# A fused two-layer graph network with experts and attention: attention sums in one bank by three short matmuls, four score and two probe banks, the quotient on GpSimd, a projected neighbour gather, and counts that are handed on

## The chip, the cores and the metric

The kernel runs as one program on one core of a Trainium2 chip. Its time is device time in microseconds, from a run without the profiler: 2309.65 us, the median of three runs (2308.03 to 2310.61). A core has a matrix engine (TensorE; PE in the rows, PEld for its weight loads), VectorE (DVE), ScalarE (ACT), GpSimd (POOL) and SyncE (SP), which each take their own list of instructions in order and meet at semaphores. Matmuls write PSUM, of which a stage here lays out up to eight banks of 128 rows x 512 fp32 numbers.

## The reference, cut to what matters

x is 2048 tokens x 256, adj a symmetric 2048 x 2048 0/1 matrix with a full diagonal. Layer 0 is a graph attention and 8 experts; layer 1, where the change is, is a neighbour mean and a multi-head attention with 16 experts.

```python
x = x + L0_gnn(layernorm(x), adj, W);  x = x + L0_experts(layernorm(x))   # top 2 of 8
# layer 1, neighbours:
X = layernorm(x); A = adj > 0
keep = A & (cumsum(A, axis=1) <= 64)           # the first 64 neighbours of a row
cnt = keep.sum(axis=1)
nb_mean = (keep @ X) / max(cnt, 1)
xj = leaky_relu(nb_mean @ W_nb.T + b_nb);  xi = leaky_relu(X @ W_line.T + b_line)
x = x + xi + where(cnt > 0, xj, 0)
# layer 1, attention over 2048 tokens, 8 heads; inputs are x @ weights, rmsnormed
q, k = [q_c, rope(q_r)], [k_c, rope(k_r)]      # 64 + 32 = 96 numbers a head
o = softmax(q @ k.T / sqrt(96)) @ v            # v: 64 numbers a head
y = o @ w_o + layernorm(x)
x = x + y + shared_expert(rmsnorm(y)) + experts(rmsnorm(y))   # 4 of 16
```

## The kernel before, in words

Products that need fp32 accuracy run as fp16 pairs: a number is a high part and a low part (the residue), and three matmuls (high x high, low x high, high x low; helper `matmul3`, lines 325 to 327) make one product. N = 2048 tokens are T = 16 tiles of P = 128, or G = 4 column groups of GN = 512; D = 256, KD = 2.

*Neighbours of layer 1* (`l1_gnn`). `make_triangle` has GpSimd fill a matrix of ones (`ones16`) and an upper triangle. `keep_first_neighbors` goes over the 16 row chunks c of the transposed adjacency `adjT`. First VectorE copies the diagonal blocks back (L1195). Per chunk VectorE adds the chunk to a running sum of all rows so far (L1204, 2048 columns, two buffers `before`); TensorE makes, for each of four column groups, the running count from the triangle and this chunk plus all-ones and the running sum, in one of eight banks; VectorE multiplies the chunk by "count <= 64" (L1210, the keep products) and adds two rows of the layer-0 experts' output, fetched by GpSimd's indirect DMAs, to x (L1217). Then `normalize_and_turn` ("g1n_") makes layernorm(x), its transposed fp16 pair `xnT` and, for the next stage, a token-major pair `xn_hi`, `xn_lo`; the two weight matrices are turned and split beside it. `neighbor_mean` has TensorE sum kept rows for each of 16 query tiles over 16 chunks, high and low part (L1239, L1240; column 257 is the count), and VectorE divide by the count (L1251 to L1256). `normalize_and_turn` runs a second time ("g1m_") to turn the mean. `gnn_outputs` has TensorE make both projections per tile, and VectorE five kinds of operation on them (L1298 to L1309).

*Attention* (`attention`) is written out as one list per engine. A group is one head and 512 queries (8 x 4 = 32 groups, n); a group has 16 tiles (m, 128 keys x 512 queries), 512 in all. TensorE's list per tile, in this order: three score matmuls of 512 columns (L1605 to L1607) into one of SB = 3 score banks; one probe matmul for the tile LEAD = 24 places ahead (L1615) into the one probe bank, from which VectorE takes the row maxima (L1719); then, for the tile LAG = 5 places back, the sums (L1633, L1635): for each of four blocks of 128 queries, exp's high part times [low part of v, high part of v, one] in 129 columns, and exp's low part times [high part of v, one] in 65 columns. So low-by-high and high-by-high end in different columns of `out`, which takes two banks per group, for two groups. The eight banks are 3 score + 1 probe + 2 x 2 sums.

ScalarE computes exp of a score bank as high part (and, for two tiles of three, a second time in fp32 as `prob`). The residue is GpSimd's for these (L1700, from `prob`), and VectorE's for every third tile, `by_dve`, straight from the score bank (L1750). A score bank is free again after ScalarE's high part, or after VectorE's residue.

At tile FIN = 7 of a group the group before is finished: ScalarE copies the 64 low columns out, VectorE takes the reciprocal of the sum of exp, adds the two parts, and multiplies (L1710, L1711, L1714). At tile TURN = 10 TensorE turns the negated maxima of the next group into a row, in the next score bank (L1620), which VectorE rounds (L1731).

## Time and profile before

| | |
|---|---|
| median of three runs | 2309.65 us (2308.03 to 2310.61) |
| profiled execution: own time / span | 2312.27 us / 2310.5 us |
| mean granted TensorE clock | 0.878 of full speed |
| busy: PE, DVE, ACT, POOL | 77%, 66%, 53%, 20% |
| counting (`keep_`), first copy to last addition | 759.5 to 842.5 us |
| normalisation and weights ("g1n_", "g1w_") | 842.8 to 873.5 us |
| neighbour mean, its turning, both outputs | 873.5 to 991.5 us |
| attention, first score matmul to last quotient | 1228.6 to about 1916 us |

The span is the profiled execution from its first to its last instruction; the 1.8 us beside it lie before and after. A granted clock of 1.00 in a row is TensorE at 2.4 GHz, 0.50 at 1.2 GHz. Times in the rows count from the start of the span. The shown ends of matmuls are modelled, and they overlap; the distance of two starts is read as what one costs.

### The profile page before, as it was taken

How to read it: one execution, taken by the hardware profiler on the slowest of the kernel's cores; microseconds unless marked ns; L12 is line 12 of the kernel's file. 1: busy time of each engine (PE TensorE's matmuls, PEld its weight loads, DVE VectorE, ACT ScalarE, POOL GpSimd, SP SyncE). 2: the span in 40 equal slices, each digit the busy share in tenths (PEclk: the TensorE clock that was granted, in tenths of full speed). 3: DMA queues.
4: the chain of work that ended last, by engine and by line, in shares of the span. 5: the costliest groups of instructions: out<-in, count | busy, mean ns of one | idle time of the engine just before them, and what ended most of it. 6: DMA issues, size and time to landing. Idle time of an engine off the chain costs nothing. (4 is left out here: it accounts for less than half of the span.)

```text
span 2310.5 us, 42910 instructions
## 1 busy us (share of the span) xinstructions
PE 1786.8 (77%) x13881; PEld 1133.5 (49%) x13881; DVE 1529.8 (66%) x3189; ACT 1228.1 (53%) x2333; POOL 463.7 (20%) x421
## 2 busy tenths in 40 slices
PE   4578873488888449724659999999999997399997
PEld 4345552367777118512434555555555556155554
DVE  5546656277777782674777766767776754677886
ACT  3498872156565010113555888888888882244332
POOL 0000000500000320000003555555555560000000
PEclk7699995599999869856888999999999997599999
DMA  8030000555654110010783112001001000000001
GB/s 327 5 105 1 0 1 1 178 188 195 219 191 142 54 36 1 5 34 6 146 166 90 33 48 75 15 26 38 18 22 38 1 2 1 0 1 0 0 0 37
DMA packets 110640, 141.22 MB, mean 61 GB/s; under 512 B 31080, under 2 KB 95664, under 8 KB 106928
## 3 DMA queue, kind: packets, MB, share of 16 engines
q1 hardware_dynamic: 104496, 114.35, 16.4%
q10 hardware_dynamic: 2944, 16.84, 2.7%
q0 software_dynamic: 3072, 8.39, 1.1%
q8 instruction: 72, 1.18, 0.2%
q14 instruction: 56, 0.46, 0.1%
HBM read 104.24 MB, written 35.19 MB: 60 GB/s over the span
## 5 line engine op out<-in xcount | busy, mean ns | idle before, releaser
L1700 POOL TENSOR_TENSOR att_p_lo<-att_prob,att_p_hi 128x512 f16<-128x512 f32 x342 | 394.6, 1155 | 684.4 <-ACT att_p_hi L1684 676.3
L1719 DVE TENSOR_REDUCE att_part<-att_probe 128x1 f32<-128x512 f32 x494 | 341.2, 691 | 185.1 <-PE att_probe L1615 185.1
L1683 ACT ACTIVATE att_prob<-att_score 128x512 f32<-128x512 f32 x342 | 204.4, 598 | 105.7 <-PE att_score L1607 72.2
L1633 PE MATMUL att_out<-a1m_v,att_p_hi 128*128 128x129 f16 x2048 | 246.3, 220 | 0.7 <-POOL att_p_lo L1700 0.6
L1635 PE MATMUL att_out<-a1m_v,att_p_lo 128*128 128x65 f16 x2048 | 231.1, 192 | 0.0
L1605 PE MATMUL att_score<-a1m_qk 97*128 97x512 f16 x512 | 195.6, 382 | 22.2 <-DVE att_p_lo L1750 20.6
L1635 PEld LDWEIGHTS att_out<-a1m_v,att_p_lo 128*128 128x128 f16 x2048 | 183.8, 98 | 56.6
L1615 PE MATMUL att_probe<-a1m_qk 96*128 96x512 f16 x494 | 188.8, 382 | 27.1 <-DVE att_part L1719 26.8
L1684 ACT ACTIVATE att_p_hi<-att_score 128x512 f16<-128x512 f32 x342 | 202.9, 593 | 0.0
L1606 PE MATMUL att_score<-a1m_qk 96*128 96x512 f16 x512 | 194.9, 381 | 0.0
L1607 PE MATMUL att_score<-a1m_qk 96*128 96x512 f16 x512 | 193.6, 378 | 0.0
L1633 PEld LDWEIGHTS att_out<-a1m_v,att_p_hi 128*128 128x128 f16 x2048 | 187.1, 97 | 10.9 <-POOL att_p_lo L1700 1.0
L1057 ACT ACTIVATE e_act<-e_up,e_b 128x256 f32<-128x256 f32 x184 | 75.5, 494 | 119.1 <-PE e_up L327 119.0
L1615 PEld LDWEIGHTS att_probe<-a1m_qk 96*128 96x128 f16 x494 | 47.4, 96 | 165.1 <-DVE att_part L1719 161.0
L1750 DVE TENSOR_TENSOR att_p_lo<-att_score,att_p_hi 128x512 f16<-128x512 f32 x170 | 115.8, 681 | 13.1 <-ACT att_score L1678 13.1
L1677 ACT ACTIVATE att_p_hi<-att_score 128x512 f16<-128x512 f32 x170 | 101.7, 598 | 35.4 <-PE att_score L1607 20.1
L325 PE MATMUL e_up<-m_hT_hi,m_w_hi 128*128 128x512 f16 x272 | 104.1, 383 | 18.5 <-DVE m_w_lo L1968 18.5
L325 PE MATMUL e_up<-e_hT,e_w_hi 128*128 128x256 f16 x368 | 103.0, 280 | 19.1 <-DVE e_w_lo L1081 18.6
L1959 ACT ACTIVATE e_hid_hi<-e_mixed 128x512 f16<-128x512 f32 x68 | 42.8, 629 | 135.9 <-DVE e_mixed L1990 135.9
L1979 DVE SCALAR_TENSOR_TENSOR l_res<-e_down,m_comb,l_res 128x256 f32<-128x256 f32 x272 | 112.3, 477 | 0.0
L326 PE MATMUL e_up<-m_hT_lo,m_w_hi 128*128 128x512 f16 x272 | 104.0, 382 | 0.0
L327 PE MATMUL e_up<-m_hT_hi,m_w_lo 128*128 128x512 f16 x272 | 103.9, 382 | 0.0
(470 smaller groups left out, 4587.3 us busy)
## 6 DMA issues: line engine op xcount, KB each, us to landing
e_raw<-in_L_ffn_W SPq DMA_DIRECT2D x46, 1024.0 KB, 5.9
adj_raw<-in_adj SPq DMA_DIRECT2D x16, 1024.0 KB, 6.6
a1m_qk<-qk_dram ACTq DMA_DIRECT2D x16, 768.0 KB, 8.0
h_slots<-cos_zeros SPq DMA_DIRECT2D x23, 256.0 KB, 3.3
e_rows<-h_slots SPq DMA_DIRECT2D x23, 256.0 KB, 5.1
y_slots<-e_y SPq DMA_DIRECT2D x23, 256.0 KB, 2.2
v_dram<-a1h_V SPq DMA_DIRECT2D x32, 130.0 KB, 6.1
a1m_v<-v_dram ACTq DMA_DIRECT2D x8, 520.0 KB, 9.0
```

The source lines that it names most:

```text
L325: pe.matmul(out, lhsT=a_hi, rhs=b_hi, start=first, stop=False)
L1605: pe.matmul(bank[:, :], lhsT=keys[0:QK + 1, K_HI, cc], rhs=keys[0:QK + 1, Q_HI, gg], start=True, stop=False)
L1606: pe.matmul(bank[:, :], lhsT=keys[0:QK, K_HI, cc], rhs=keys[0:QK, Q_LO, gg], start=False, stop=False)
L1607: pe.matmul(bank[:, :], lhsT=keys[0:QK, K_LO, cc], rhs=keys[0:QK, Q_HI, gg], start=False, stop=True).then_inc(scored, 1)
L1615: pe.matmul(bank[:, :], lhsT=keys[0:QK, Q_HI, t * P:(t + 1) * P], rhs=keys[0:QK, K_HI, gg], start=True, stop=True).then_inc(probed, 1)
L1633: pe.matmul(out[b][:, q, 0:2 * UP + 1], lhsT=p_hi[m % NB][:, qq], rhs=v[h % 2][:, c, 0:2 * UP + 1], start=c == 0 and q % 2 == 0, stop=Fals ...
L1635: last = pe.matmul(out[b][:, q, UP:2 * UP + 1], lhsT=p_lo[m % NB][:, qq], rhs=v[h % 2][:, c, UP:2 * UP + 1], start=False, stop=c == T - 1, ...
L1683: act.activation(prob[i % PB][:, :], bank[:, :], ACT.Exp).then_inc(prob_done, 1)
L1684: act.activation(p_hi[b][:, :], bank[:, :], ACT.Exp).then_inc(hi_done, 1)
L1700: pool.tensor_tensor(p_lo[m % NB][:, :], prob[i % PB][:, :], p_hi[m % NB][:, :], ALU.subtract).then_inc(pool_low, 1)
L1719: dve.tensor_reduce(part[r // T % 2][:, r % T // G, r % G:r % G + 1], bank[:, :], AXF, ALU.max).then_inc(reduced, 1)
L1750: dve.tensor_tensor(p_lo[(m - 1) % NB][:, :], score[place(m - 1) % SB][:, :], p_hi[(m - 1) % NB][:, :], ALU.subtract).then_inc(dve_low, 1)
```

## The change

Attention: the high and low products of v are summed in the same 65 columns, so a block of 128 queries takes three matmuls (65, 64 and 65 columns) and `out` one bank per group. The two freed banks become a fourth score bank and a second probe bank; the probe matmul waits for the reduction of two tiles before. ScalarE copies all 65 columns per block out (`copy_out`); VectorE takes only the reciprocal, two tiles later (FIN + 2); GpSimd multiplies (`divide`, at FIN + 4).

Neighbours: `keep_first_neighbors` is written out without a hardware loop; the counts of a chunk's last row, which ScalarE copies from the bank, go as `carry` into the next chunk's matmul with a matrix whose last row is one (`last_row`), in place of running sum and all-ones. The token-major pair is not made. `project_and_gather` replaces the mean, the second turning and the outputs: all 16 tiles are first multiplied by both weight matrices side by side (512 columns), the neighbour half is split into `y_hi`, `y_lo`, and the kept rows of the projected numbers are then summed per tile; VectorE divides, adds the bias, bends and adds to x.

```diff
...
+            for c in range(T):
+                pe.wait_ge(restored, c + 1)
                 for g in range(G):
                     n = G * c + g
...
+                    if n >= 8:
                         pe.wait_ge(kept, n - 7)
                     gg = slice(g * GN, (g + 1) * GN)
...
-                    pe.matmul(count[b][:, :], lhsT=upper[:, :], rhs=adjT[:, ds(c, 1), gg], start=True, stop=False)
-                    pe.matmul(count[b][:, :], lhsT=ones16[:, :], rhs=before[p % 2][:, gg], start=False, stop=True).then_inc(counted, 1)
...
+                    own = pe.matmul(count[n % 8][:, :], lhsT=upper[:, :], rhs=adjT[:, c, gg], start=True, stop=c == 0)
+                    if c:
+                        pe.wait_ge(carried, n - G + 1)
+                        own = pe.matmul(count[n % 8][:, :], lhsT=last_row[:, :], rhs=carry[g][:, :], start=False, stop=True)
+                    own.then_inc(counted, 1)
+        @block.scalar
+        def _(act):
+            for n in range(G * T):
+                act.wait_ge(counted, n + 1)
+                act.activation(carry[n % G][:, :], count[n % 8][:, :], ACT.Copy).then_inc(carried, 1)
         @block.vector
         def _(dve):
...
-            dve.memset(before[0][:, :], 0.0).then_inc(cleared, 1)
...
-                dve.tensor_tensor(before[1 - p % 2][:, :].unsqueeze(1), before[p % 2][:, :].unsqueeze(1), adjT[:, ds(c, 1), :],
-                                  ALU.add).then_inc(summed, 1)
...
+            for c in range(T):
+                dve.tensor_copy(adjT[:, c, c * P:(c + 1) * P], diag[:, c, :]).then_inc(restored, 1)
+            for c in range(T):
                 for g in range(G):
...
+                    n, gg = G * c + g, slice(g * GN, (g + 1) * GN)
+                    dve.wait_ge(carried, n + 1)
+                    dve.scalar_tensor_tensor(adjT[:, c, gg], count[n % 8][:, :], float(NEIGHBORS), adjT[:, c, gg],
+                                             ALU.is_le, ALU.mult).then_inc(kept, 1)
...
+def project_and_gather(nc, a, x, xnT, W_both, keep, y_hi, y_lo):
...
+            def project(t, p):
                 if past(t, NB):
...
+                    pe.wait_ge(lo_done, t - NB + 1)
+                for k in range(KD):
+                    last = matmul3(pe, prod[p][:, :], xnT[0][:, k, ds(t * P, P)], xnT[1][:, k, ds(t * P, P)],
+                                   W_both[0][:, k, :], W_both[1][:, k, :], k == 0, k == KD - 1)
+                last.then_inc(made, 1)
...
+            def gather(t, p):
+                if past(t, NB):
+                    pe.wait_ge(biased, T + t - NB + 1)
                 for c in range(T):
...
+                    if not past(t, 1):
+                        pe.wait_ge(lo_done, c + 1)
+                    pe.matmul(total[p][:, 0:D + 1], lhsT=keep[:, c, ds(t * P, P)], rhs=y_hi[:, c, 0:D + 1], start=c == 0, stop=False)
+                    last = pe.matmul(total[p][:, 0:D], lhsT=keep[:, c, ds(t * P, P)], rhs=y_lo[:, c, :], start=False, stop=c == T - 1)
                 last.then_inc(summed, 1)
+            each(pe, T, NB, project)
+            each(pe, T, NB, gather)
+        @block.scalar
+        def _(act):
+            def split(t, p):
+                act.wait_ge(made, t + 1)
+                act.activation(y_hi[:, ds(t, 1), 0:D], prod[p][:, D:2 * D].unsqueeze(1), ACT.Copy, scale=UNWS).then_inc(hi_done, 1)
+            each(act, T, NB, split)
...
+            dve.memset(y_hi[:, :, D:D + 1], 1.0)
+            dve.wait_ge(loaded, 32)
+            def bend_and_add(u, t, p, weight):
+                dve.wait_ge(biased, u + 1)
+                dve.scalar_tensor_tensor(leaky[p][:, :], val[p][:, :], 0.01, val[p][:, :], ALU.mult, ALU.max).then_inc(bent, 1)
+                xt = x[:, ds(t, 1), :]
+                dve.wait_ge(bent, u + 1)
+                if weight is None:
+                    dve.tensor_tensor(xt, leaky[p][:, :].unsqueeze(1), xt, ALU.add).then_inc(added, 1)
+                else:
+                    dve.scalar_tensor_tensor(xt, leaky[p][:, :].unsqueeze(1), weight, xt, ALU.mult, ALU.add).then_inc(added, 1)
+            def line(t, p):
+                dve.wait_ge(hi_done, t + 1)
+                dve.scalar_tensor_tensor(val[p][:, :], prod[p][:, 0:D], UNWS, b_line[:, :], ALU.mult, ALU.add).then_inc(biased, 1)
+                dve.scalar_tensor_tensor(y_lo[:, ds(t, 1), :], prod[p][:, D:2 * D].unsqueeze(1), UNWS, y_hi[:, ds(t, 1), 0:D],
+                                         ALU.mult, ALU.subtract).then_inc(lo_done, 1)
+                bend_and_add(t, t, p, None)
+            def neighbors(t, p):
...
+                dve.tensor_scalar(has[p][:, :], total[p][:, D:D + 1], 0.0, None, ALU.is_gt)
...
+                if not past(t, 1):
+                    dve.wait_ge(added, T)
+                dve.scalar_tensor_tensor(val[p][:, :], total[p][:, 0:D], inv[p][:, :], b_nb[:, :], ALU.mult,
+                                         ALU.add).then_inc(biased, 1)
+                bend_and_add(T + t, t, p, has[p][:, :])
+            each(dve, T, NB, line)
+            each(dve, T, NB, neighbors)
...
+            pool.affine_select(out=last_row[:, :], in_=last_row[:, :], compare_op=ALU.is_ge, fill=0.0, base=1 - P,
+                               pattern=[[0, P]], channel_multiplier=1)
...
-        neighbor_mean(nc, adjT, xn_hi, xn_lo, mean, has)
-        normalize_and_turn(nc, "g1m_", ident, mean, D, None, *meanT)
-        gnn_outputs(nc, a, x, xnT, meanT, W_line, W_nb, has)
+            normalize_and_turn(nc, "g1n_", ident, x, D, "layer", *xnT, together=both)
+        project_and_gather(nc, a, x, xnT, W_both, adjT, y_hi, y_lo)
...
-    NB, PB, SB, LAG, FIN, LEAD, TURN = 8, 4, 3, 5, 7, 24, 10
+    NB, PB, SB, LAG, FIN, LEAD, TURN = 8, 4, 4, 5, 7, 24, 10
...
+        total = [s.sb(f"total{i}", [P, TG, UP + 1]) for i in range(2)]
...
+        probe = [s.ps(f"probe{i}", [P, GN]) for i in range(2)]
+        out = [s.ps(f"out{i}", [P, TG, P]) for i in range(2)]
...
+                    pe.wait_ge(copied_out, m // T - 1)
                 for q in range(TG):
                     qq = slice(q * P, (q + 1) * P)
...
+                    sums, hi, lo = out[b][:, q, 0:UP + 1], p_hi[m % NB][:, qq], p_lo[m % NB][:, qq]
+                    v_lo, v_hi_one = v[h % 2][:, c, 0:UP], v[h % 2][:, c, UP:2 * UP + 1]
+                    pe.matmul(sums, lhsT=hi, rhs=v_hi_one, start=c == 0 and q == 0, stop=False, skip_group_check=True)
+                    pe.matmul(out[b][:, q, 0:UP], lhsT=hi, rhs=v_lo, start=False, stop=False, skip_group_check=True)
+                    last = pe.matmul(sums, lhsT=lo, rhs=v_hi_one, start=False, stop=c == T - 1, skip_group_check=True)
                 last.then_inc(weighed, 1)
...
+                    if m >= 2:
+                        pe.wait_ge(reduced, m + LEAD - 1)
+                    look_ahead(m + LEAD, probe[m % 2])
...
+            def copy_out(n):
                 act.wait_ge(weighed, T * (n + 1))
                 if n >= 2:
+                    act.wait_ge(divided, n - 1)
+                act.activation(total[n % 2][:, :, :], out[n % 2][:, :, 0:UP + 1], ACT.Copy).then_inc(copied_out, 1)
...
+            def divide(n):
+                b, g, h = n % 2, n % G, n // G
+                pool.wait_ge(inverted, n + 1)
+                pool.tensor_tensor(heads[:, g * TG:(g + 1) * TG, h * UP:(h + 1) * UP], total[b][:, :, 0:UP],
+                                   inv[b][:, :].unsqueeze(2).to_broadcast([P, TG, UP]), ALU.mult).then_inc(divided, 1)
             for m in range(TILES):
+                if m % T == FIN + 4 and m >= T:
+                    divide(m // T - 1)
...
+                dve.wait_ge(copied_out, n + 1)
                 if n >= 2:
                     dve.wait_ge(divided, n - 1)
-                dve.reciprocal(inv[b][:, :], out[b][:, :, 2 * UP]).then_inc(inverted, 1)
-                dve.tensor_tensor(total[b][:, :, :], out[b][:, :, UP:2 * UP], v_low[b][:, :, :], ALU.add).then_inc(summed, 1)
...
-                dve.tensor_tensor(heads[:, g * TG:(g + 1) * TG, h * UP:(h + 1) * UP], total[b][:, :, :],
-                                  inv[b][:, :].unsqueeze(2).to_broadcast([P, TG, UP]), ALU.mult).then_inc(divided, 1)
+                dve.reciprocal(inv[n % 2][:, :], total[n % 2][:, :, UP]).then_inc(inverted, 1)
...
-                if c == FIN and n:
+                if c == FIN + 2 and n:
                     finish(n - 1)
```

TensorE in the middle of the attention's first heads, before: one tile's scores (bank `att_score0`), probe, and the first of four pairs of sum matmuls; the digits are the buffers' numbers.

```order
L1605 MATMUL att_score0<-a1m_qk1 128x512
L1606 MATMUL att_score0<-a1m_qk1 128x512
L1607 MATMUL att_score0<-a1m_qk1 128x512
L1615 MATMUL att_probe<-a1m_qk0 128x512
L1633 MATMUL att_out0<-a1m_v1,att_p_hi4 128x129
L1635 MATMUL att_out0<-a1m_v1,att_p_lo4 128x65
```

The same place in the changed kernel:

```order
L1588 MATMUL att_score3<-a1m_qk1 128x512
L1589 MATMUL att_score3<-a1m_qk1 128x512
L1590 MATMUL att_score3<-a1m_qk1 128x512
L1598 MATMUL att_probe1<-a1m_qk0 128x512
L1617 MATMUL att_out0<-a1m_v1,att_p_hi4 128x65
L1618 MATMUL att_out0<-a1m_v1,att_p_hi4 128x64
L1619 MATMUL att_out0<-a1m_v1,att_p_lo4 128x65
```

The pair of 129 and 65 columns has become 65, 64 and 65 into the same bank; scores and probes name a fourth score bank and a second probe bank.

VectorE around tiles 7 to 10 of a group, before (`att_part` are row maxima, `att_inv` the reciprocal, `a_heads` the quotients, `att_negated` and `att_rows` the turned row):

```order
L1719 TENSOR_REDUCE att_part<-att_probe 128x1 x2
L1710 RECIPROCAL att_inv<-att_out 128x4
L1711 TENSOR_TENSOR att_total<-att_out,att_v_low 128x256
L1714 TENSOR_TENSOR a_heads<-att_total,att_inv 128x4x64
L1725 TENSOR_REDUCE att_negated<-att_part 128x4
L1719 TENSOR_REDUCE att_part<-att_probe 128x1
L1750 TENSOR_TENSOR att_p_lo<-att_score,att_p_hi 128x512
L1719 TENSOR_REDUCE att_part<-att_probe 128x1 x2
L1731 CAST att_rows<-att_score 4x128
```

The same place in the changed kernel:

```order
L1706 TENSOR_REDUCE att_part<-att_probe 128x1 x2
L1712 TENSOR_REDUCE att_negated<-att_part 128x4
L1706 TENSOR_REDUCE att_part<-att_probe 128x1
L1737 TENSOR_TENSOR att_p_lo<-att_score,att_p_hi 128x512
L1706 TENSOR_REDUCE att_part<-att_probe 128x1
L1702 RECIPROCAL att_inv<-att_total 128x4
L1706 TENSOR_REDUCE att_part<-att_probe 128x1
L1718 CAST att_rows<-att_score 4x128
```

The sum and the quotient are gone from VectorE's list, and the reciprocal, now read from `att_total`, stands two reductions later, behind the residue and just ahead of the row's rounding.

VectorE at the start of the counting, before:

```order
L94 COMPARE_AND_BRANCH
L1197 MEMSET keep_before 128x1024
L1204 TENSOR_TENSOR keep_before<-keep_before,adjT 128x2048
L1210 SCALAR_TENSOR_TENSOR adjT<-keep_count,adjT 128x512 x4
L1217 SCALAR_TENSOR_TENSOR x<-keep_fetched,weights,x 128x256 x2
```

and in the changed kernel:

```order
L874 UNCONDITIONAL_BRANCH
L1192 UNCONDITIONAL_BRANCH
L1195 COPY adjT<-diag 128x128 x16
L1200 SCALAR_TENSOR_TENSOR adjT<-keep_count,adjT 128x512 x4
L1207 SCALAR_TENSOR_TENSOR x<-keep_fetched,weights,x 128x256 x2
```

The clearing and the running sum are gone; per chunk four keep products and two additions to x remain.

## Rows read from the trace of the kernel before

**Rows 1.** The page: span, and busy time of each engine.

```profile
span 2310.5 us, 42910 instructions
...
PE 1786.8 (77%) x13881; PEld 1133.5 (49%) x13881; DVE 1529.8 (66%) x3189; ACT 1228.1 (53%) x2333; POOL 463.7 (20%) x421
```

**Rows 2.** Stretch of groups 1 to 29: us, busy (instructions), PEclk, DMA share, GB/s.

```profile
1249.76:1876.41 626.65, 578.74 (x5603) 329.63 (x5600) 439.56 (x765) 508.80 (x958) 357.20 (x310) 1.00 0.11 31
```

**Rows 3.** TensorE in time: start us, us, engine, line, operation, out<-in, [idle<-releaser].

```profile
1600.36 0.38 PE L1605 MATMUL att_score<-a1m_qk 97*128 97x512 f16 x1
...
1601.01 0.38 PE L1615 MATMUL att_probe<-a1m_qk 96*128 96x512 f16 x1
1601.22 0.22 PE L1633 MATMUL att_out<-a1m_v,att_p_hi 128*128 128x129 f16 x1
...
1601.57 0.38 PE L1605 MATMUL att_score<-a1m_qk 97*128 97x512 f16 x1
```

**Rows 4.** VectorE and TensorE in time, around a group's end.

```profile
1606.28 0.17 DVE L1710 RECIPROCAL att_inv<-att_out 128x4 f32<-128x4 f32 x1
...
1607.52 0.68 DVE L1719 TENSOR_REDUCE att_part<-att_probe 128x1 f32<-128x512 f32 x1
...
1608.26 0.39 PE L1615 MATMUL att_probe<-a1m_qk 96*128 96x512 f16 x1 [1.00 <-DVE att_part L1719]
```

**Rows 5.** TensorE in time, around a turned row.

```profile
1652.43 0.27 PE L1620 MATMUL att_score<-ident,att_negated 128*4 128x128 f32 x1
...
1652.89 0.38 PE L1605 MATMUL att_score<-a1m_qk 97*128 97x512 f16 x1
...
1655.30 0.39 PE L1605 MATMUL att_score<-a1m_qk 97*128 97x512 f16 x1 [1.03 <-DVE att_p_lo L1750]
```

**Rows 6.** Groups of instructions, one weight load: count | busy, mean ns | idle before.

```profile
L1633 PEld LDWEIGHTS att_out<-a1m_v,att_p_hi 128*128 128x128 f16 x2048 | 187.1, 97 | 10.9 <-POOL att_p_lo L1700 1.0
```

**Rows 7.** TensorE in time, router: first and last of 27 matmuls.

```profile
1993.02 0.17 PE L325 MATMUL m1r_logits<-l_Wg_hi,m_hT_hi 128*128 128x16 f16 x1 [1.36 <-PEq L2031]
...
1993.71 0.17 PE L327 MATMUL m1r_logits<-l_Wg_hi,m_hT_lo 128*128 128x16 f16 x1
```

**Rows 8.** VectorE in time, counting stage: first copy, and the last two chunks.

```profile
759.46 1.70 DVE L1195 COPY adjT<-diag 128x128 f16<-128x128 f16 x8 [4.43 <-PEq L1316]
...
834.17 2.49 DVE L1210 SCALAR_TENSOR_TENSOR adjT<-keep_count,adjT 128x512 f32 x4
836.57 0.48 DVE L1217 SCALAR_TENSOR_TENSOR x<-keep_fetched,weights,x 128x256 f32 x1
...
837.60 1.22 DVE L1204 TENSOR_TENSOR keep_before<-keep_before,adjT 128x2048 f16<-128x2048 f16 x1
...
841.35 0.47 DVE L1217 SCALAR_TENSOR_TENSOR x<-keep_fetched,weights,x 128x256 f32 x1
841.98 0.49 DVE L1217 SCALAR_TENSOR_TENSOR x<-keep_fetched,weights,x 128x256 f32 x1 [0.15 <-DVE x L1217]
```

**Rows 9.** Staging instructions of the two normalisations: min/median/max ns, first to last start.

```profile
L269 DVE TENSOR_SCALAR g1n_stage<-x,g1n_mean,g1n_rstd x16: 406/408/414, 850.3 to 868.9; 128x256 f32 x12, 128x256 f32<-128x256 f32 x4
...
L269 DVE TENSOR_SCALAR g0n_stage<-x,g0n_mean,g0n_rstd x16: 404/406/414, 69.1 to 85.3; 128x256 f32 x12, 128x256 f32<-128x256 f32 x4
```

**Rows 10.** TensorE and VectorE in time: first mean matmul, last tiles of both stages.

```profile
873.47 0.37 PE L1239 MATMUL mean_total<-g_xn_hi,adjT 128*128 128x257 f16 x1 [1.67 <-PEq L1342]
...
928.47 0.16 DVE L1251 TENSOR_SCALAR g_has<-mean_total 128x1 f32 x1 [2.45 <-PE mean_total L1240]
...
931.98 0.16 DVE L1251 TENSOR_SCALAR g_has<-mean_total 128x1 f32 x1 [2.46 <-PE mean_total L1240]
...
989.01 0.42 DVE L1298 SCALAR_TENSOR_TENSOR go_val<-go_prod,go_b_line 128x256 f32<-128x256 f32 x1
...
990.34 0.42 DVE L1306 TENSOR_TENSOR x<-go_leaky,x 128x256 f32 x1
990.98 0.48 DVE L1309 SCALAR_TENSOR_TENSOR x<-go_leaky,g_has,x 128x256 f32 x1 [0.22 <-DVE x L1306]
```

More of the change, by code:

```diff
@@ L1156, in keep_first_neighbors @@
         s = Scope(nc, ctx, "keep_")
-        before = [s.sb(f"before{i}", [P, N], F16) for i in range(2)]
+        carry = [s.sb(f"carry{g}", [P, GN], F16) for g in range(G)]
         fetched = [s.sb(f"fetched{i}", [P, D]) for i in range(YB)]
@@ L1220, in _ @@
-            each(dve, T, 4, chunk)
-def neighbor_mean(nc, keep, xn_hi, xn_lo, mean, has):
+                        dve.wait_ge(added, n)
+                    dve.scalar_tensor_tensor(x[:, c, :], fetched[n % YB][:, :], weights[:, k, c:c + 1], x[:, c, :],
+                                             ALU.mult, ALU.add).then_inc(added, 1)
+def project_and_gather(nc, a, x, xnT, W_both, keep, y_hi, y_lo):
     NB = 4
     with ExitStack() as ctx:
-        s = Scope(nc, ctx, "mean_")
-        inv, cnt = [s.sb(f"inv{i}", [P, 1]) for i in range(NB)], [s.sb(f"cnt{i}", [P, 1]) for i in range(NB)]
+        s = Scope(nc, ctx, "go_")
+        b_line, b_nb = s.sb("b_line", [P, D]), s.sb("b_nb", [P, D])
+        val = [s.sb(f"val{i}", [P, D]) for i in range(NB)]
+        leaky = [s.sb(f"leaky{i}", [P, D]) for i in range(NB)]
+        inv, cnt, has = ([s.sb(f"{n}{i}", [P, 1]) for i in range(NB)] for n in ("inv", "cnt", "has"))
+        prod = [s.ps(f"prod{i}", [P, 2 * D]) for i in range(NB)]
@@ L1229, in neighbor_mean, with _ @@
         total = [s.ps(f"total{i}", [P, 512]) for i in range(NB)]
-        summed, counted, inverted, used = (s.sem(n) for n in ("summed", "counted", "inverted", "used"))
+        loaded, made, hi_done, lo_done, summed = (s.sem(n) for n in ("loaded", "made", "hi", "lo", "summed"))
+        biased, bent, added, counted, inverted = (s.sem(n) for n in ("biased", "bent", "added", "counted", "inverted"))
         block = ctx.enter_context(nc.Block())
+        @block.sync
+        def _(sp):
+            for b, src in zip((b_line, b_nb), (a["L1_gnn_b_line"], a["L1_gnn_b_nb"])):
+                sp.dma_start(b[:, :], src.unsqueeze(0).to_broadcast([P, D])).then_inc(loaded, 16)
@@ L1564, in attention @@
         pool_lows = lambda m: m + 1 - (m + 1) // 3
-        early_bank = lambda r: (score + [probe])[r % 4]
         def place(m):
@@ L1701, in _ @@
                                        ALU.subtract).then_inc(pool_low, 1)
+            divide(GROUPS - 1)
         @block.vector
@@ L1737, in _ @@
                     cut(0)
-                reduce(r, early_bank(r))
+                reduce(r, score[r % SB])
                 if r == LEAD - 5:
```

147 lines of the change are left out of this document (23 added, 124 removed).

## The prediction

> **What bounds the kernel now.** I read the page first, then each engine's busy time over the attention stretch, then the order of time inside it, then the stretches of the first three edits. The span is 2310.5 us and no engine fills it: TensorE (PE) is busy 77% [rows 1]. So the bound has to be read stage by stage.
>
> Attention is the longest stage. From group 1 to group 30 (29 groups of 16 tiles) it takes 626.65 us at a granted clock of 1.00, the 2.4 GHz level; PE is busy 578.74, ScalarE 508.80, VectorE 439.56, GpSimd 357.20 [rows 2]. PE is nearest to full, and inside a tile it is full: the score matmul of one tile starts at 1600.36, the probe at 1601.01, the sums at 1601.22, the next tile at 1601.57. Three score matmuls and one probe take 4 x 0.217 = 0.87 us, the eight sum matmuls 0.35, a tile 1.215 [rows 3]. Sixteen such tiles are 19.44 us, but a group takes 626.65 / 29 = 21.61. The missing 2.17 us per group are stops. The reader should see two kinds. At a group's end VectorE runs reciprocal, sum and quotient ahead of the next reduction, from 1606.28 to 1607.52, and the probe matmul, which has one bank, starts 1.00 us late for it [rows 4]. At the row that is turned inside each group (1652.43), the transpose takes a score bank; a later score matmul then waits 1.03 us for the residue that VectorE computes in the bank [rows 5]. The turn itself costs PE 1652.89 - 1652.43 - 0.35 = 0.11 us.
>
> In the layer-1 neighbour stages another engine sets the time. Counting (keep) is a VectorE stage: one chunk takes 841.35 - 836.57 = 4.78 us without a gap, of which 2.40 are the four keep products and 837.60 - 836.57 = 1.03 the two additions to x; the rest, 1.35, is the running sum of 1.22 us with its handover [rows 8]. Then come the normalisation (first to last staging 18.6 us, [rows 9]), and from 873.47 to 991.46 the mean over neighbours (PE, 3.51 us per tile), its transposition, and the output projection (VectorE) [rows 10].
>
> **The change part by part.**
>
> *Sums in one bank by three matmuls.* Per query block 129 + 65 columns become 65 + 64 + 65: the same 194, in three instructions for two. Today a pair takes 0.35 / 4 = 87.4 ns; 194 columns at 2.4 GHz are 80.8, so each matmul costs some 3.3 ns beside its columns. A third adds 3.3 ns, 13 per tile: 6.8 us over 512 tiles. What the trace does not show is a run of loads each hidden by only 64 columns. From below: 0, since the columns are the same. From above: every short matmul takes the mean of today's eight, 43.7 ns, so 12 x 43.7 = 0.52 us per tile, 90 us in all. The nearest row decides: 27 matmuls of 16 columns, each with a 128x128 load of its own, start 0.69 / 26 = 26.5 ns apart [rows 7]; a load thus fits behind 64 columns (27 ns). I take 6.8 us. A tile becomes 1.228.
>
> *Probe and score banks.* The score matmuls wait for the bank of four places ago instead of three, the probe for the reduction of two tiles ago. Each gives one tile, 1.2 us, to a producer that is late by 1.00 or 1.03 us at the matmul [rows 4, 5]. The two stops should go.
>
> *Reciprocal alone on VectorE.* ScalarE copies 260 instead of 256 elements per row: nothing. VectorE loses the sum and the quotient, 1.2 us down to one op of 0.17 [rows 4], which stands two reductions later, when the copy has long landed. The quotient goes to GpSimd, 32 times 256 elements. GpSimd's residues of 512 elements take 357.20 / 310 = 1.15 us [rows 2]; so 0.58 to 1.15 us each, hidden: GpSimd is idle 43% of this stretch, and the residue of a tile is summed only five tiles on. If that cover failed it would cost up to 32 x 1.15 = 37 us.
>
> Sum: a group becomes 16 x 1.228 + 0.11 = 19.76; 29 groups 573.0, a gain of 53.6. The last groups add about 1 (one more stop at a group's end). Attention: -54. If only the stop at the group's end went, and half of the rest stayed, it would be some -29.
>
> *Counting.* The running sum (1.35 per chunk) goes; TensorE gets the count so far through a copy by ScalarE. VectorE's chunk is then 2.40 + 1.03 = 3.43. Today the stage takes 759.46 to 842.47, 83.0 us. Then: 16 copies at 1.70 / 8 = 0.21 us, 3.4, and 16 x 3.43 = 54.9, so 58.3; a second triangle on GpSimd ahead adds about 0.3. The hidden chain: a product waits for ScalarE's copy, that for the matmul, that for the copy one chunk before. ScalarE needs 4 x 508.80 / 958 = 2.1 us per chunk (its mean operation of 512 columns in [rows 2]), PE 8 x 0.217 at 2.4 GHz and 3.4 at 1.2; both stay within 3.43, with eight banks to run ahead. Best case -24.4; worst, if the chain of matmul and copy ran one column group after the other at an estimated 1.3 us (two matmuls at 1.2 GHz 0.87, or one 0.43, a copy 0.53, handovers), 5.2 us per chunk: 83.2 + 3.7 - 83.0, about +4. I take -24. The indirect loads of rows keep their lead of two chunks, now 6.9 us; today VectorE waits for none of them [rows 8], and I cost them at nothing.
>
> *Normalisation.* Without the token copies it is the stage of layer 0: 16.2 us from first to last staging instead of 18.6 [rows 9]. -2.5.
>
> *Projection before the gather.* The mean's own transposition goes, and one of two passes. Start: six matmuls of 512 columns, 2.6 us at 1.2 GHz, and ScalarE's high part, or the load of the biases: 3.5 us. Per tile VectorE has four ops: three at 0.33 (four ops stand in 990.34 - 989.01 = 1.33) and one that waits for the op before it, 0.64 (990.98 - 990.34): 1.64 us, 26.2 for 16 [rows 10]. PE needs 6 x 0.217 = 1.3, hidden at 2.4 GHz. The gather's first tile ends with the last low part, some 0.7 before that: 873.47 + 3.5 + 26.2 - 0.7 = 902.5. Fifteen more tiles at 931.98 - 928.47 = 3.51 give 955.1, the last tile's VectorE ops 2.3 more: 957.4 instead of 991.46. -34. Bounds: -39 (no op waits for another) and -19 (PE at 1.2 GHz throughout: 2.6 per tile).
>
> Total: -54 - 24 - 2.5 - 34 = -114.5. The profiled execution took 2312.3 us, 1.8 of them around its span; it becomes 2197.8. The median of the three runs is 2309.65, 2.6 lower: **2195**.
>
> **The rivals.**
>
> *The short matmuls are paced by their weight loads (slower).* Each load stands in the trace at 97 ns [rows 6]. If 12 per tile ran end to end, the sums took 1.16 us instead of 0.36: 512 x 0.80 = +410, 2605 us. It decides from the point where 12 x 512 longer matmuls eat the gain: 114.5 / 6144 = 18.6 ns each, so at 49 ns per short matmul. Against it: eight loads pass in 0.35 us today [rows 3], and 27 in 0.69 [rows 7]. The Trainium skill states such a rule (TensorE: Matmul & The Clock Gate, section "Back-to-back issue gap"): in streams of load and matmul, about 81 ns per matmul at 128 columns. As an estimate by that page, 12 x 81 ns would be 0.97 us, +312 us, about 2507. The trace does not agree: 44 ns each.
>
> *The turn's stop stays.* The 1.03 us at the turn is nearly a whole tile, and the residue on VectorE waits behind two other ops there; if half of that stop stays (0.85 us per group x 30), 2220.
>
> *Counting is bound by the handover.* PE at 1.2 GHz needs 3.4 us per chunk, as much as VectorE, and each matmul waits for a copy. If the chunk stays near 4.7 us, 2215; if it is 5.2, 2195 + 28 = 2223.
>
> *The projection runs at 1.2 GHz.* PE has pauses there: 16 x 2.6 instead of 26.2: 2210. Against it: the projection of today paces itself by VectorE too.
>
> *The change doesn't do what it says: ScalarE becomes the bound.* It is busy 508.80 / 464 = 1.10 us per tile [rows 2]; with the stops gone nothing hides its copies and load commands: 0.05 per tile gives 2220.
>
> **How the numbers follow.** Forecast 0.68; turn 0.10; handover 0.09; projection 0.06; ScalarE 0.05; weight loads 0.02. The likeliest case's own range is 2184 to 2208 (3.3 ns per matmul doubled or gone, the projection's ops +-3 us, counting +-5). The next three cases reach to 2223, and the range 3 further for their own spread. Range 2181 to 2226. This measurement tells 0.2%, about 4.6 us, from no change; only the weight loads end above, so faster 0.975, same 0.005, slower 0.02.
>
> **What would show it.** Right: score matmuls 1.23 us apart through a whole group, with one place at 1.34; no probe matmul that waits for a reduction; GpSimd's quotient under 1.2 us; 3.4 us per chunk in counting with VectorE gapless; no transposition between two neighbour stages, and about 84 us from the first projection to the last addition. Wrong: short sum matmuls more than 31 ns apart; waits of score matmuls on residues; VectorE waiting for ScalarE's copies in counting; matmuls of 512 columns 0.43 us apart in the projection.

## The result, and the profile after

The changed kernel takes 2197.74 us (median of four runs, 2193.50 to 2198.37); the kernel before took 2310.13 beside it. The ratio is 0.9511, with an interval of 0.9494 to 0.9527: faster, by 112 us. The forecast was 2195, with a range of 2181 to 2226.

The page of the profiled execution (2198.37 us, span 2196.6), as [rows 1] of before:

```profile
span 2196.6 us, 46122 instructions
...
PE 1771.2 (81%) x15797; PEld 1142.8 (52%) x15797; DVE 1468.9 (67%) x3060; ACT 1258.6 (57%) x2381; POOL 481.0 (22%) x454
```

The span fell by 113.9 us. Cut at the same marks in both traces (first diagonal copy, last addition to x, first projection or mean matmul, last addition, first score matmul, end of the last quotient), the stages follow one another and add up to the span:

| stretch | before | after | difference | forecast |
|---|---|---|---|---|
| up to the first diagonal copy | 759.46 | 758.41 | -1.1 | 0 |
| counting | 83.01 | 56.36 | -26.7 | -24 |
| normalisation and weights | 31.00 | 28.65 | -2.4 | -2.5 |
| mean and outputs / projection and gather | 117.99 | 83.42 | -34.6 | -34 |
| up to the first score matmul | 237.16 | 236.12 | -1.0 | 0 |
| attention | 687.39 | 638.48 | -48.9 | -54 |
| after it | 394.49 | 395.16 | +0.7 | 0 |

**Attention.** Busy time per engine over groups 1 to 29 of the changed kernel (us, then PE, PEld, DVE, ACT, POOL, granted clock, DMA share, GB/s), to be laid beside [rows 2]:

```profile
1182.77:1762.78 580.01, 576.29 (x7460) 352.21 (x7457) 415.51 (x707) 508.18 (x958) 373.36 (x339) 1.00 0.12 33
```

The same 29 groups take 580.01 us instead of 626.65, and PE is busy 576.29 of them. A group takes 20.00 us (forecast 19.76). TensorE in time, one tile, as in [rows 3]:

```profile
1500.62 0.38 PE L1588 MATMUL att_score<-a1m_qk 97*128 97x512 f16 x1
...
1501.28 0.38 PE L1598 MATMUL att_probe<-a1m_qk 96*128 96x512 f16 x1
1501.49 0.19 PE L1617 MATMUL att_out<-a1m_v,att_p_hi 128*128 128x65 f16 x1
1501.53 0.19 PE L1618 MATMUL att_out<-a1m_v,att_p_hi 128*128 128x64 f16 x1
1501.55 0.19 PE L1619 MATMUL att_out<-a1m_v,att_p_lo 128*128 128x65 f16 x1
...
1501.86 0.38 PE L1588 MATMUL att_score<-a1m_qk 97*128 97x512 f16 x1
```

From one score matmul to the next 1.24 us (median of the stretch 1.234; forecast 1.228; the median before is 1.217, which the prediction read as 1.215). The sums begin 1501.49 and end with the next tile at 1501.86: 0.366 us for twelve short matmuls. Around a turned row, where [rows 5] showed a wait:

```profile
1555.72 0.38 PE L1588 MATMUL att_score<-a1m_qk 97*128 97x512 f16 x1
...
1556.59 0.27 PE L1603 MATMUL att_score<-ident,att_negated 128*4 128x128 f32 x1
...
1557.07 0.38 PE L1588 MATMUL att_score<-a1m_qk 97*128 97x512 f16 x1
...
1558.30 0.38 PE L1588 MATMUL att_score<-a1m_qk 97*128 97x512 f16 x1
```

The turn stands between the starts 1555.72 and 1557.07, which are 1.35 us apart; the next score matmul follows 1.23 later, and none waits. In the whole stretch TensorE's list of waits has one entry above 1 us (total, times, longest):

```profile
PE att_score L1588 <- DMA a1m_qk<-att_rows: 5.2, 6, 1.6
```

One of the six (1.57 us) is the very first score matmul, which waited as long before. The other five, 3.6 us, are new: they stand at the second group of a head. The first groups of heads 1 to 6 take 0.1 to 1.5 us more than the 19.83 us of the others, 4.8 us in all.

**Counting.** VectorE at its start and at its end, as in [rows 8]:

```profile
758.41 1.74 DVE L1195 COPY adjT<-diag 128x128 f16<-128x128 f16 x16 [4.67 <-PEq L1303]
760.07 2.47 DVE L1200 SCALAR_TENSOR_TENSOR adjT<-keep_count,adjT 128x512 f16<-128x512 f32 x4
...
807.92 2.48 DVE L1200 SCALAR_TENSOR_TENSOR adjT<-keep_count,adjT 128x512 f16<-128x512 f32 x4
810.32 1.07 DVE L1207 SCALAR_TENSOR_TENSOR x<-keep_fetched,weights,x 128x256 f32<-128x256 f32 x2
811.31 2.48 DVE L1200 SCALAR_TENSOR_TENSOR adjT<-keep_count,adjT 128x512 f16<-128x512 f32 x4
813.70 1.07 DVE L1207 SCALAR_TENSOR_TENSOR x<-keep_fetched,weights,x 128x256 f32<-128x256 f32 x2
```

A chunk takes 811.31 - 807.92 = 3.39 us without a gap (forecast 3.43). The sixteen copies take 1.74 together; the forecast had given them 3.4.

**Projection and gather.** VectorE, first projection tile, end of the projection, and the last tiles of the gather, as in [rows 10]:

```profile
846.82 0.42 DVE L1279 SCALAR_TENSOR_TENSOR go_val<-go_prod,go_b_line 128x256 f32<-128x256 f32 x1 [3.24 <-DMA go_b_nb<-in_L_gnn_b_nb]
847.16 0.41 DVE L1280 SCALAR_TENSOR_TENSOR g_y_lo<-go_prod,g_y_hi 128x256 f16<-128x256 f32 x1
...
871.32 0.41 DVE L1280 SCALAR_TENSOR_TENSOR g_y_lo<-go_prod,g_y_hi 128x256 f32 x1
...
872.54 0.15 DVE L1286 TENSOR_SCALAR go_has<-go_total 128x1 f32<-128x1 f32 x1
...
924.82 0.16 DVE L1286 TENSOR_SCALAR go_has<-go_total 128x1 f32<-128x1 f32 x1 [1.48 <-PE go_total L1247]
...
926.36 0.48 DVE L1275 SCALAR_TENSOR_TENSOR x<-go_leaky,go_has,x 128x256 f32 x1
```

VectorE starts 846.82 - 843.42 = 3.4 us after the first matmul (forecast 3.5). The last low part ends 0.8 us before the gather's first tile is taken up at 872.54, 29.1 us after the first matmul (forecast 29.0); fifteen tiles later it is 924.82, 3.49 us each (forecast 3.51).

The quotient on GpSimd (min/median/max ns, first to last start) lies at the low end of the 0.58 to 1.15 us that the prediction gave it:

```profile
L1682 POOL TENSOR_TENSOR a_heads<-att_total,att_inv x32: 609/612/617, 1197.4 to 1800.8; 128x256 f32<-128x256 f32 x32
```

### The profile page after: what moved, and what is told of

Read it like the earlier page. It is cut to its first block and busy times, and to the rows that moved or that the text cites. A ratio compares the mean times of both kernels' runs of the same rounds, so it can differ in the third digit from the quotient of the medians.

```text
span 2196.6 us, 46122 instructions
## 1 busy us (share of the span) xinstructions
PE 1771.2 (81%) x15797; PEld 1142.8 (52%) x15797; DVE 1468.9 (67%) x3060; ACT 1258.6 (57%) x2381; POOL 481.0 (22%) x454
## 5 line engine op out<-in xcount | busy, mean ns | idle before, releaser
L1706 DVE TENSOR_REDUCE att_part<-att_probe 128x1 f32<-128x512 f32 x488 | 336.8, 690 | 172.7 <-PE att_probe L1598 172.7
L1617 PE MATMUL att_out<-a1m_v,att_p_hi 128*128 128x65 f16 x2048 | 238.6, 192 | 0.6 <-POOL att_p_lo L1692 0.6
L1619 PE MATMUL att_out<-a1m_v,att_p_lo 128*128 128x65 f16 x2048 | 238.0, 194 | 0.0
L1618 PE MATMUL att_out<-a1m_v,att_p_hi 128*128 128x64 f16 x2048 | 236.6, 191 | 0.0
L1617 PEld LDWEIGHTS att_out<-a1m_v,att_p_hi 128*128 128x128 f16 x2048 | 192.0, 97 | 61.9 <-POOL att_p_lo L1692 0.9
L1618 PEld LDWEIGHTS att_out<-a1m_v,att_p_hi 128*128 128x128 f16 x2048 | 189.9, 97 | 57.1
L1619 PEld LDWEIGHTS att_out<-a1m_v,att_p_lo 128*128 128x128 f16 x2048 | 188.3, 96 | 0.0
```

The source lines that it names most:

```text
L1617: pe.matmul(sums, lhsT=hi, rhs=v_hi_one, start=c == 0 and q == 0, stop=False, skip_group_check=True)
L1618: pe.matmul(out[b][:, q, 0:UP], lhsT=hi, rhs=v_lo, start=False, stop=False, skip_group_check=True)
L1619: last = pe.matmul(sums, lhsT=lo, rhs=v_hi_one, start=False, stop=c == T - 1, skip_group_check=True)
L1706: dve.tensor_reduce(part[r // T % 2][:, r % T // G, r % G:r % G + 1], bank[:, :], AXF, ALU.max).then_inc(reduced, 1)
```

## The experiments

Attention times below are from the first score matmul to the start of the last quotient, 637.9 us in the changed kernel. Whole times are compared within one chip or by the ratio to the kernel before, which took 2309 to 2315 us on the chips used.

### One bank less, one relief less

One probe bank, the rest as changed:

```diff
-                    if m >= 2:
-                        pe.wait_ge(reduced, m + LEAD - 1)
-                    look_ahead(m + LEAD, probe[m % 2])
+                    pe.wait_ge(reduced, m + LEAD)
+                    look_ahead(m + LEAD, probe[0])
...
-                    reduce(m + LEAD, probe[m % 2])
+                    reduce(m + LEAD, probe[0])
```

> The changed kernel with one probe bank (the second stays unused): the probe matmul waits again for the reduction of the tile before. Theory (both parts are needed in part): VectorE's reduction starts 0.41 us after the probe and takes 0.69, so of a tile of 1.234 us little is left, and the ops that stand among the reductions once per group (0.16 for the negated maxima, 0.17 reciprocal, 0.27 rounding) show as stops of 0.3 to 0.5 us per group: +9 to +15, 2207 to 2213 us. Rival 1: taking sum and quotient off VectorE was enough: no stop, 2198. Rival 2: the second bank alone removed the stop: about 1.1 us per group comes back, +34, 2232.

Attention 639.8 us; groups inside a head take 19.83 us as in the changed kernel; the ratio to before is 0.9531 (0.9517 to 0.9546), the whole 2205.46 us. TensorE's waits:

```profile
PE att_score L1588 <- DMA a1m_qk<-att_rows: 3.7, 6, 1.0
...
PE att_probe L1598 <- DVE att_part L1705: 0.2, 1, 0.2
```

One probe matmul waited 0.2 us in all. Rival 1 held: from group 1 on the relief of VectorE was enough. The 2 us over the changed kernel's attention lie in group 0, which takes 21.79 us instead of 19.81. About 1.4 of them are the clock: over this group TensorE was granted 0.85 here and 0.91 in the changed kernel. In the other runs with these banks and sums the group takes 19.7 to 21.1 us. The other 0.6 us are two tiles, 1.18 and 1.55 us instead of 0.87 and 1.23, which both kernels with one probe bank show. The whole is 4.3 us above that of the next experiment on the same chip; of 4.6 us between the two traces 1.8 stand in the attention and 3.1 behind it, which the edits don't touch.

The quotient on VectorE, two probe banks kept:

```diff
                 dve.reciprocal(inv[n % 2][:, :], total[n % 2][:, :, UP]).then_inc(inverted, 1)
+                dve.wait_ge(inverted, n + 1)
+                dve.tensor_tensor(heads[:, g * TG:(g + 1) * TG, h * UP:(h + 1) * UP], total[b][:, :, 0:UP],
+                                  inv[b][:, :].unsqueeze(2).to_broadcast([P, TG, UP]), ALU.mult).then_inc(divided, 1)
...
-                if m % T == FIN + 4 and m >= T:
-                    divide(m // T - 1)
```

> The changed kernel with the quotient on VectorE right behind the reciprocal, two probe banks kept. Theory: 0.17 + 0.65 us and a hand-over on VectorE stay below the 1.23 us that the second bank gives, so no probe matmul waits; the rounding of the turned row comes up to 0.8 us later, which lengthens the six waits for rows by up to that: 2198 to 2203 us. Rival: the relief of VectorE was what removed the stop; then 0.9 us per group comes back, +28, 2226.

Attention 637.9 us, no probe matmul waits, 0.951 (0.9496 to 0.9525), 2201.20 us. The theory held: with the sum gone from VectorE, the second bank is enough too.

Both undone:

> The changed kernel with both undone: one probe bank and the quotient on VectorE. Theory: the stop at a group's end is back: 0.17 + 0.65 and the hand-over ahead of the reduction, together with the 0.3 to 0.5 us of the other small ops, about 1.0 to 1.3 us per group, +31 to +40: 2229 to 2238 us. Rival: with the fourth score bank the stop is absorbed elsewhere: below 2213.

Attention 646.1 us, +8.3, of which 2.0 lie in group 0 as with one probe bank; 0.9544 (0.953 to 0.9559), 2210.02 us. The stop is back in part. TensorE's waits, first here, then in the kernel before:

```profile
PE att_probe L1598 <- DVE att_part L1700: 6.8, 10, 1.0
```

```profile
PE att_probe L1615 <- DVE att_part L1719: 26.8, 29, 1.0
```

It is back in every third group only: eight of the ten waits are 0.8 to 1.0 us long and stand in groups 3, 6, 9, 15, 18, 21, 24 and 27 (counted from 0), seven of which take 20.80 us instead of 19.83. The expected 31 to 40 us missed. So the second bank and GpSimd's quotient each remove the same 7 us, not one half each. These 7 us are the rest of a larger stop: the other 20 of the 26.8 us went with something that all these kernels share. Candidates are VectorE's sum, which is gone, the finish two tiles later and the fourth score bank; no run takes them apart.

### The fourth score bank

```diff
-    NB, PB, SB, LAG, FIN, LEAD, TURN = 8, 4, 4, 5, 7, 24, 10
+    NB, PB, SB, LAG, FIN, LEAD, TURN = 8, 4, 3, 5, 7, 24, 10
```

> The changed kernel with three score banks (the fourth stays unused). Theory: the stop at the turned row is a matter of banks, since the transposed row takes one and VectorE's residue holds another; it comes back with 0.88 us per group (0.60 and 0.39 us over a tile at the two places behind the turn before the change, less 0.11 for the turn itself), +26 over 30 groups: attention 664 us from first score to last quotient instead of 638, 2224 us in all. Rival: taking sum and quotient off VectorE has removed this stop too, as it did alone for the stop at the group's end: no change, 638 and 2198.

Attention 662.0 us, +24.1; 0.9609 (0.9595 to 0.9624), 2221.12 us. The theory held: groups take 21.06, 20.91 and 20.15 us in turn, in the mean 0.88 more than 19.83. With the longer groups the waits for rows nearly go (0.5 us in all), so the attention grows by less than 26 us. The wait of [rows 5] is back, twenty-one times:

```profile
PE att_score L1588 <- DVE att_p_lo L1737: 19.8, 21, 1.0
```

### What a short matmul costs

```diff
-                    pe.matmul(sums, lhsT=hi, rhs=v_hi_one, start=c == 0 and q == 0, stop=False, skip_group_check=True)
+                    pe.matmul(out[b][:, q, 0:33], lhsT=hi, rhs=v[h % 2][:, c, UP:UP + 33], start=c == 0 and q == 0, stop=False,
+                              skip_group_check=True)
+                    pe.matmul(out[b][:, q, 33:UP + 1], lhsT=hi, rhs=v[h % 2][:, c, UP + 33:2 * UP + 1], start=False, stop=False,
+                              skip_group_check=True)
```

> The changed kernel with the 65 columns of exp's high part times [high part of v, one] done as 33 and 32 columns: the same columns, a fourth matmul and weight load per query block. Theory (a short matmul costs its columns and a few ns beside them): 4.6 ns each, as the tile of 1.234 us shows for the third matmul, so 18 ns per tile, +9 us: a tile of 1.252, 2207 us. Rival (a matmul is paced by its weight load, of which the shortest distance seen so far is 26.5 ns): each pair of halves takes 53 ns instead of 32, 85 ns per tile, +44: a tile of 1.32, 2242. Second rival (loads of 97 ns end to end): far above 2400.

A tile of 1.318 us, 0.9682 (0.9667 to 0.9697), 2239.38 us: the theory fell, the first rival's time held to 3 us. TensorE, one tile:

```profile
1500.82 0.38 PE L1588 MATMUL att_score<-a1m_qk 97*128 97x512 f16 x1
...
1501.68 0.18 PE L1617 MATMUL att_out<-a1m_v,att_p_hi 128*128 128x33 f16 x1
1501.71 0.18 PE L1619 MATMUL att_out<-a1m_v,att_p_hi 128*128 128x32 f16 x1
1501.74 0.19 PE L1621 MATMUL att_out<-a1m_v,att_p_hi 128*128 128x64 f16 x1
1501.77 0.19 PE L1622 MATMUL att_out<-a1m_v,att_p_lo 128*128 128x65 f16 x1
1501.80 0.18 PE L1617 MATMUL att_out<-a1m_v,att_p_hi 128*128 128x33 f16 x1
...
1502.14 0.38 PE L1588 MATMUL att_score<-a1m_qk 97*128 97x512 f16 x1
```

The matmuls of 33 and 32 columns, which at 2.4 GHz hold 14 and 13 ns of columns, start 0.03 us apart like those of 64 columns: the sixteen take 1.318 - 0.868 = 0.45 us, 28 ns each. From the starts in this trace, a matmul of 33 columns holds the next one off for 27 ns on average, one of 32 columns for 25 and one of 64 columns for 28; the shortest distance is 24 ns. So halving the columns hardly shortens a matmul here, and the third matmul per block was nearly free because it split columns that were long enough, not because a matmul costs only a few ns. What sets these 25 to 28 ns stays open: the weight load, as the rival has it, or the matmul's own issue. Every matmul of these traces has a load of its own, so no run tells the two apart.

### Where the row comes late

In the changed kernel the next head's loads move to tile 13:

```diff
-                if m % HEAD == FIN + 1 and 1 <= h < HEADS - 1:
+                if m % HEAD == TURN + 3 and 1 <= h < HEADS - 1:
```

Issues of the load and of the row's DMA (start us, us), and the busy share of the DMA engines in 40 slices of 0.75 us, before (from 1490 us):

```profile
1498.39 0.31 ACTq L1525 DMA_DIRECT2D a1m_qk<-qk_dram  x1
1503.11 0.57 SPq L1762 DMA_DIRECT2D a1m_qk<-att_rows  x1
```

```profile
DMA  0000000000009799999979900000000000000000
```

The load is issued at 1498.39, the DMA engines are busy to some 1507.2, and the next group begins at 1508.9: the row comes in just ahead. The same place after the change (from 1405 us), and the score matmul that waits:

```profile
1413.14 0.31 ACTq L1509 DMA_DIRECT2D a1m_qk<-qk_dram  x1
1416.75 0.58 SPq L1749 DMA_DIRECT2D a1m_qk<-att_rows  x1
1423.76 0.39 PE L1588 MATMUL att_score<-a1m_qk 97*128 97x512 f16 x1 [1.34 <-DMA a1m_qk<-att_rows]
```

```profile
DMA  0000000000009699999999840000000000000000
```

Now the load begins at 1413.14, the engines are busy to about 1422.6, the group would begin at 1422.3, and its first score matmul starts at 1423.76. From the load's issue to the next group there were 10.5 us and are 9.1.

> The changed kernel, with ScalarE issuing the next head's loads (2 MB) at tile 13 of a head's first group instead of tile 8; nothing else. In the changed kernel the first score matmul of the second group of six heads waits for the DMA of the turned row (5.2 us in six waits; 4.5 us over the usual distance of two tiles). Theory: the row's DMA, issued at tile 10, runs on the same DMA engines behind those loads; then the six waits vanish and the time falls by 4.5 to 2193 us. Rival: the row is late because groups are shorter now, whatever else is in flight; then the waits stay and the time stays at 2198. Second rival: the later loads collide with the next row or miss their own use; then new waits appear in the next group, 2198 or more.

Attention 633.6 us, 4.2 less (groups 1 to 29 are 4.9 us shorter, group 0 is 0.6 longer); none of the five waits is left (the expectation had counted the first score matmul's among them), and groups 1 to 29 take 19.83 us each. 0.9498 (0.9485 to 0.9511), 2198.88 on a chip on which the kernel before took 2314.71. The theory held for the waits; whether the whole falls as much was then measured beside the changed kernel.

> The changed kernel itself, beside the two others on one chip, as their reference: 638 us from first score to last quotient, six waits for rows of 4 to 6 us in all, and the ratio to the kernel before as first measured, 0.951.

> The kernel with the next head's loads issued at tile 13, beside the changed kernel on the same chip. Theory: its attention stretch is 4.2 us shorter and the whole shorter by as much, 0.2%. Rival: the loads' traffic, now later, costs elsewhere what the waits cost here: no difference between the two.

On one chip: changed kernel 2196.77 us (2196.33 to 2199.38; 0.9518, 0.9505 to 0.9531), loads later 2194.40 (2191.34 to 2196.16; 0.9506, 0.9493 to 0.9519). The attention stretch is 634.1 us instead of 639.5, and groups 1 to 29 take 575.1 instead of 580.3. The medians differ by 2.4 us, and the intervals of the ratios overlap: the waits are gone for certain, the gain in the whole is likely and not secured.

### The parts by themselves

The kernel before with the changed attention alone:

> The kernel before with the changed attention alone. Theory: the parts add, since the stages follow one another: attention takes 638 us instead of 687, a ratio of 0.979 to the kernel before (2261 on the chip of the first measurement). Rival: part of the gain in the attention comes from what stands ahead of it (the state in which loads or the clock are left): attention over 645.

Attention 638.7 us, 0.9783 (0.9768 to 0.9798), 2261.64 us: the attention's gain does not hang on the neighbour stages, and the parts add.

The kernel before with its counting written out, the arithmetic as it was:

```diff
-            each(dve, T, 4, chunk)
+            each_flat(dve, T, 4, chunk)
```

`each_flat` runs the same body for 0 to T - 1 without a loop; TensorE's chunks and the diagonal copies are written out in the same way.

> The kernel before with the counting stage written out without a hardware loop, its arithmetic unchanged (running sum on VectorE, all-ones matmul). Theory: the loop's own instructions cost only where operations are short: the 16 diagonal copies take 1.7 us instead of 3.4, a chunk stays at 4.78: -1.7, 2308 us, no difference that can be measured. Rival: the loop also costs 0.04 to 0.2 us per chunk, -2.4 to -5.

0.9981 (0.9972 to 0.9990), 2306.92 us against 2312.01: the rival held. VectorE, start and last chunks:

```profile
757.36 1.75 DVE L1200 COPY adjT<-diag 128x128 f16<-128x128 f16 x16 [4.44 <-PEq L1321]
759.39 0.91 DVE L1202 MEMSET keep_before<- 128x1024 uint32 x1 [0.28 <-DVE adjT L1200]
...
827.32 2.48 DVE L1215 SCALAR_TENSOR_TENSOR adjT<-keep_count,adjT 128x512 f16<-128x512 f32 x4
...
831.97 2.48 DVE L1215 SCALAR_TENSOR_TENSOR adjT<-keep_count,adjT 128x512 f16<-128x512 f32 x4
```

Sixteen copies in 1.75 us, and a chunk of 831.97 - 827.32 = 4.65 us instead of 4.78; the stage takes 78.1 us instead of 83.0. So of the 26.7 us in counting 4.9 come from leaving the loop and the rest from handing counts on, which drops the running sum and its clearing.

### A version that beats both

Loads later, and the tokens' own half of the projection is copied out by ScalarE and finished by VectorE beside the gather:

```diff
+                act.activation(own[:, ds(t, 1), :], prod[p][:, 0:D].unsqueeze(1), ACT.Copy, scale=UNWS).then_inc(kept_own, 1)
...
+            each(dve, T, NB, low)
...
+            each(dve, T, NB, both)
```

`low` makes the low part only; `both` does the own half and then the neighbours' half of a gathered tile.

> As the one before, and the tokens' own half of the projection is copied out by ScalarE and finished by VectorE beside the gather, so that in the projection VectorE makes only the low part (0.34 us per tile instead of 1.56). Theory: the projection is then paced by TensorE, 13 matmuls of 0.43 and 83 of 0.217 us, 23.6 us to the last one, and the gather's first tile ends some 3.5 us earlier; beside the gather VectorE is busy 3.0 to 3.3 of 3.51 us per tile and stays hidden: 3.5 us less than the one before. Rival: VectorE becomes the bound of the gather, or TensorE stays at 1.2 GHz: as much as before or more.

2187.10 us (2186.15 to 2190.65), 0.9481 (0.9468 to 0.9493): 9.7 us below the changed kernel on the same chip. VectorE's waits in the stage show who sets the time (total, times, longest):

```profile
DVE g_y_lo L1284 <- ACT go_own L1262: 17.2, 16, 3.3
...
DVE go_has L1294 <- PE go_total L1251: 4.1, 13, 0.9
```

In the projection VectorE now waits for ScalarE's copy after each tile, and in the gather still for TensorE's sums (13 times): VectorE has not become the bound. From the first projection matmul to the next stage's first operation it takes 81.8 us, against 84.1 with the loads later alone. That is 2.3 less, not 3.5, since the gather's first tile is taken up only 2.55 us earlier (26.35 instead of 28.90 us after the first projection matmul), and the tiles behind it stand 3.51 us apart instead of 3.48. The rest of the 7.3 us between these two medians lies outside that stage; 3.1 of the 4.7 us between their traces lie between that stage and the first score matmul. No edit touches that stretch, and it takes 233.6 to 243.9 us in the runs here, so only the 2.3 us can be put down to this edit.

## Where the prediction held and where it missed

**Sums by three matmuls: right at 64 columns, wrong as a rule.** 3.3 ns per added matmul were forecast, (1.234 - 1.217) / 4 = 4.3 measured; with the tile before read 2 ns too short, that is 3 us over the attention. The reason was half wrong: a matmul of 64 columns with its load takes hardly longer than its columns, as [rows 7] suggested, but there is no slack, as the split shows. The rival of weight loads rightly looked for a floor under a short matmul, but it lies at 25 to 28 ns, not at the 97 of [rows 6], and that the load sets it is not shown; the rival's point of decision, 49 ns, was not reached. Before the change a matmul of 129 columns held the next one off for 58 ns on average, by the starts in the trace of groups 1 to 29. The Trainium skill (TensorE: Matmul & The Clock Gate, section "Back-to-back issue gap") gives about 81 ns per matmul of 128 columns in streams of load and matmul. The trace does not agree: 58 ns.

**Banks.** Both stops went. The turn's stop is the fourth bank's (24 us). At the group's end the prediction let bank and relief act together; the runs show that, once the sum is gone and the finish stands later, either alone removes the 7 us that are left of the stop. One rival was priced wrongly: half of the turn's stop was put at 0.85 us per group, but half of 1.03 us is 0.52, and the run with three banks shows 0.88 for the whole stop.

**The missed step.** "The two stops should go", and the sum with it, did not ask what the stops had covered: with shorter groups the DMA of the row no longer comes in ahead of the next group, once per head, since the next head's 2 MB go first. It costs 4.8 us over six groups; without it groups 1 to 29 are 4.9 us shorter. That the loads cause it is shown by moving them; that they do it by holding the DMA engines is read from the busy shares. The other groups take 19.83 us instead of 19.76, 2.2 us over 29; together this is the gap between 53.6 us forecast and 46.6 measured over groups 1 to 29. The groups at both ends gave 2.3 instead of 1.

**Quotient.** Hidden, as forecast: 0.61 us, and TensorE waits 0.6 us for a GpSimd residue in all, as much as before. ScalarE did not become the bound either: it is busy 508.18 of 580.01 us, and TensorE's only other waits in the attention are those for rows.

**Counting.** The chunk came as forecast (3.39 us against 3.43), and the hand-over stayed hidden. The mis-sized term is the copies: 3.4 us forecast, 1.74 measured, since [rows 8] had timed the first eight inside the hardware loop; the 0.04 us per chunk has the same source. The indirect loads, put at nothing, cost a little: VectorE now waits for one of them.

```profile
DVE x L1207 <- DMA keep_fetched<-y_slots,slots: 0.6, 1, 0.6
```

In three other runs with the same counting this wait is 1.9 to 2.3 us.

**Normalisation and projection.** -2.4 and -34.6 against -2.5 and -34. The rival of 1.2 GHz holds for the first fourteen matmuls only; two stretches of the projection (us, busy, granted clock third from the end):

```profile
843.42:847.20 3.78, 3.78 (x9) 1.32 (x10) 0.45 (x3) 0.38 (x1) 0.00 (x0) 0.50 0.22 69
847.50:866.00 18.50, 18.50 (x83) 8.20 (x82) 16.39 (x47) 5.01 (x14) 0.00 (x0) 0.95 0.00 0
```

TensorE, busy throughout, starts its matmuls 0.43 us apart for the first 5.5 us, at a granted 0.50, and 0.22 us apart from 849.29 on; the 0.95 of the second row is the mean over the change. VectorE waits 0.8 us once for it.

So that the total came within 3 us is in part luck, since errors of opposite sign met: the attention gained 5 us less than forecast, the counting 2.7 more. Another 1 us each came ahead of the counting and of the attention; these stretches take 755.5 to 759.9 and 233.6 to 243.9 us in the runs here, so that is no effect of the change that could be told from scatter.

## What to carry to other kernels

When a stop is taken out, list the transfers that were in flight beside it and how long before their use they landed: here 1.4 us less from load to use were enough to make a row late that had never been waited for. A stop can have two sufficient cures; take one away at a time before paying for both. And splitting a matmul was nearly free here only down to some 64 columns: the third matmul of a block cost 4 ns, the fourth (1.318 - 1.234) / 4 = 21.

## What the runs showed of the hardware

A short matmul with its own 128x128 weight load took 25 to 28 ns at either clock, whatever its columns: 25 for 32 columns, 27 for 33 and 28 for 64 in the split, at a granted 1.00, and 26.5 for 16 columns in the router, whose stretch stands at 0.50 in this row (27 matmuls in 0.70 us):

```profile
1993.02:1993.72 0.70, 0.70 (x27) 0.70 (x27) 0.18 (x1) 0.70 (x1) 0.12 (x1) 0.50 0.00 0
```

The Trainium skill (TensorE: Matmul & The Clock Gate, section "Back-to-back issue gap") lists an issue floor of about 25 ns for 1 to 64 columns; the 25 to 28 ns of these runs agree with it.

Operations inside a hardware loop can cost more than their own time where they are short. Four of the sixteen 128 x 128 copies of the kernel before:

```profile
761.60 1.17 DVE L1195 COPY adjT<-diag  x4 [0.44 <-issue]
```

They start 0.32 us apart, and the next four follow after 0.64; written out, the copies start 0.10 us apart. The sixteen take 4.9 us in the loop, although its first four also stand at 0.10, and 1.7 us written out.
